# Graph network on one core: keys and values of the attention layer made by one-hot products in source order and kept as 4 KB units

### What is the reference?

```python
Q = (x @ WQ).reshape(N, H, dh)
K = (x @ WK).reshape(N, H, dh)
V = (x @ WV).reshape(N, H, dh)
Eh = (edge_attr @ WE).reshape(-1, H, dh)
score = K[src] * Q[dst] / jnp.sqrt(jnp.float32(dh)) * Eh
score = jnp.exp(jnp.clip(score.sum(-1, keepdims=True), -5.0, 5.0))
msg = V[src] * score
wV = jax.ops.segment_sum(msg, dst, num_segments=N)
Z = jax.ops.segment_sum(score, dst, num_segments=N)
h_attn = (wV / (Z + ATTN_EPS)).reshape(N, D)
```

### What does the change do?

The attention layer gets a row pass of its own, of way `"kv"`: keys and values of a group's 512 slots are made by one-hot products of 256 columns from three bf16 parts, evicted by ScalarE (128 x 1024) and stored in source order to `kv_units`, 4 KB a unit. The `attn` loop gathers 128 such units a group with one indirect DMA, into a ring of 8. The table `kv` is no longer written, and the query projection is made after the new pass. The parts are cut in ten pieces, with ScalarE copying the middle one. In the first `edges` pass a set's row load is asked for two sets ahead, at the end of a set, instead of one set ahead at its start; the first cuts are made in `metadata`, whose loads come in 4 pieces instead of 8.

```diff
--- before.py
+++ after.py
@@ -57,7 +57,7 @@
 SURE = E // GSLOTS
 GCOLS = -(-GROUPS // P)
 HB = 8
-PIECES = 8
+PIECES = 4
 PGROUPS = GROUPS // PIECES
 ATRIPS = GROUPS // RING
 SETS = GROUPS // RING
@@ -161,9 +161,10 @@
     do("add", NA, RE)
     do("layer_norm", NA, D, None, None, False, XT, None, False)
 
+    do("linear_nat", [(XT, "kv", 0)], 2 * D, None, AC, None)
+    do("attn_prep")
+    do("edges", "kv", 0)
     do("linear_nat", [(XT, "q", 0)], D, None, RE, None)
-    do("linear_nat", [(XT, "kv", 0)], 2 * D, None, AC, "kv")
-    do("attn_prep")
     do("attn")
     do("attend")
     do("norm_out", RE, HT, ACT.Identity, False)
@@ -243,7 +244,8 @@
         key_row = nc.dram_tensor("key_row", [E_PAD], U16).ap()
         dst_tile_row = nc.dram_tensor("dst_tile_row", [E_PAD], U8).ap()
         ea_units = nc.dram_tensor("ea_units", [UNITS, MSG_W], F32).ap()
-        table = {"out": A["out"], "kv": nc.dram_tensor("kv_table", [N, 2 * D], F32).ap()}
+        kv_units = nc.dram_tensor("kv_units", [UNITS + P, UNIT * 2 * D], F32).ap()
+        table = {"out": A["out"]}
 
         rec_units = rec.rearrange("(u j) w -> u (j w)", j=UNIT)
         rec_gpj = rec[0:SLOTS, :].rearrange("(g p j) w -> p g j w", p=P, j=UNIT)
...
@@ -417,7 +419,7 @@
         upper = big[:, :].bitcast(BF16).rearrange("p (n t) -> p n t", t=2)[:, :, 1]
         REST, LOW = HT * NODES_PAD - EARLY, AC * NODES_PAD - EARLY
         hots_t = onehot[:, :, :].bitcast(BF16)[:, :, 0:GSLOTS]
-        kv_r = part_of_big([P, RING, PER, 2 * D], NA * NODES_PAD)
+        kv_r = part_of_big([P, Q, PER, 2 * D], HT * NODES_PAD + BKT * SUMS_W)
         eh_r = part_of_big([P, RING, PER, D])
         node_f = weights[:, 0:GROUPS * UNIT]
         oht_r = weights[:, GROUPS * UNIT:GROUPS * UNIT + 2 * GSLOTS].rearrange("p (r k e) -> p r k e", r=2, k=PER)
...
@@ -461,7 +468,7 @@
         attn_ready, score_ready, exp_done = sem("attn_ready"), sem("score_ready"), sem("exp_done")
         q_hot, q_rows = sem("q_hot"), sem("q_rows")
         divided = sem("divided")
-        kv_in, eh_in = sems("kv_in"), sems("eh_in")
+        kv_in, eh_in = sems("kv_in", Q), sems("eh_in")
         attn_hot, attn_sums = sem("attn_hot"), sem("attn_sums")
         q_row_in = sems("q_row_in", Q)
         hidden_full, hidden_free = sem("hidden_full"), sem("hidden_free")
@@ -537,15 +544,27 @@
 
 
         SUM_D, SUM_S, NAT_D, NAT_S, ATT_D = range(5)
-        own = {"sum": ("s", NAT_S, "d", SUM_D), "msg": ("s", NAT_S, "d", SUM_D), "attr": ("d", NAT_D, "s", NAT_S)}
-        PASSES = ("sum",) * LAYERS + ("attr",) + ("msg",) * LAYERS
+        own = {"sum": ("s", NAT_S, "d", SUM_D), "msg": ("s", NAT_S, "d", SUM_D), "attr": ("d", NAT_D, "s", NAT_S),
+               "kv": ("s", NAT_S, "d", SUM_D)}
+        PASSES = ("sum",) * LAYERS + ("attr",) + ("msg",) * LAYERS + ("kv",)
+        KV_PASS = len(PASSES) - 1
+        KV_CUTS, KV_CUT_W = 10, NTILES // 10 * 2 * D
+
+        def kv_rest(k):
+            return slice(k % 3 * KV_CUT_W, (k % 3 + 1) * KV_CUT_W)
+
+        def kv_piece(k):
+            return slice(k * KV_CUT_W, (k + 1) * KV_CUT_W)
 
         unit_ring = gath[:, :, :].rearrange("p r (k f) -> p r k f", f=D)
+        kv_ring = flat_gath.rearrange("p (r j w) -> p r j w", j=UNIT, w=2 * D)
 
 
         def units_of(way, g):
             if way == "attr":
                 return rec[ds(g * GSLOTS, GSLOTS), AT_EA:AT_EA + D].rearrange("(p j) w -> p j w", j=UNIT)
+            if way == "kv":
+                return kv_units[ds(g * P, P), :].rearrange("p (j w) -> p j w", j=UNIT)
             return msg_units[ds(g * P, P), :].rearrange("p (j w) -> p j w", j=UNIT)
 
 
@@ -566,6 +585,8 @@
                              blank.rearrange("p j w -> p (j w)").unsqueeze(1)
                              .to_broadcast([P, GROUPS + 1 - SURE, UNIT * REC])).then_inc(tail_blank, 16)
                 sp.dma_start(msg_units[UNITS:UNITS + P, :].rearrange("p (j w) -> p j w", j=UNIT), blank[:, :, 0:D])\
+                  .then_inc(zeroed, 16)
+                sp.dma_start(kv_units[UNITS:UNITS + P, :].rearrange("p (j w) -> p j w", j=UNIT), blank[:, :, 0:2 * D])\
                   .then_inc(zeroed, 16)
 
             def prepare():
...
@@ -617,7 +638,7 @@
                           .then_inc(meta_loaded[k], 16)
                 sp.wait_ge(words_made, PIECES)
                 sp.dma_start(word_tab, words).then_inc(tab_out, 16)
-                sp.dma_start(T(XT), A["x_t"]).then_inc(src_in, 16)
+                sp.dma_start(T(XT), A["x_t"]).then_inc(loaded, 16)
                 sp.wait_ge(tab_out, 16)
                 sp.nop(nofuse=True).then_inc(stage_done, 1)
 
@@ -642,6 +663,7 @@
                     store_row(0, 0)
                     store_row(0, 1)
                     load_row(0, 0)
+                    load_row(0, 1)
                     for c in range(DROWS):
                         w_ = min(P, GROUPS * UNIT - c * P)
                         sp.wait_ge(nodes_kept, c + 1)
@@ -657,10 +679,11 @@
                             if n["edges"] == 0 and q % RING == 0:
                                 if not (last and k >= 2):
                                     store_row(i + (k + 2) // SETS_LAP, (k + 2) % SETS_LAP)
-                                if not (last and k >= 3):
-                                    load_row(i + (k + 1) // SETS_LAP, (k + 1) % SETS_LAP)
+                            if n["edges"] == 0 and q % RING == RING - 1 and not (last and k >= 2):
+                                load_row(i + (k + 2) // SETS_LAP, (k + 2) % SETS_LAP)
                             sp.wait_ge(evicted, base + g + 1)
-                            sp.dma_start(units_of(way, g), unit_ring[:, q, :, :]).then_inc(stored[q], 16)
+                            sp.dma_start(units_of(way, g), kv_ring[:, q % RING, :, :] if way == "kv" else unit_ring[:, q, :, :])\
+                              .then_inc(stored[q], 16)
                 laps(sp, TRIPS // 2, lap)
                 if n["edges"] == 0:
                     for k in range(2):
@@ -756,6 +779,8 @@
                 w = own[way][2]
                 base, laps_before = n["edges"] * GROUPS, n["edges"] * TRIPS
                 units = rec_units if way == "attr" else msg_units
+                if way == "kv":
+                    return
                 if n["edges"] == 0:
                     for s in range(SETS):
                         if s >= RING:
@@ -776,15 +801,15 @@
                         bass.IndirectOffsetOnAxis(ap=unit_at[w][:, g:g + 1], axis=0)).then_inc(gathered[q], 16)
 
             def attn(n):
+                for q in range(Q):
+                    pool.wait_ge(stored[q], 16 * TRIPS * len(PASSES))
                 for g in range(GROUPS):
-                    q = g % RING
-                    if g >= RING:
-                        pool.wait_ge(attn_ready, g - RING + 1)
-                    for k in range(PER):
-                        pool.indirect_dma_start(
-                            kv_r[:, q, k, :], None, table["kv"],
-                            bass.IndirectOffsetOnAxis(ap=src_at[:, g * PER + k:g * PER + k + 1], axis=0))\
-                            .then_inc(kv_in[q], 16)
+                    q = g % Q
+                    if g >= Q:
+                        pool.wait_ge(attn_ready, g - Q + 1)
+                    pool.indirect_dma_start(
+                        kv_r[:, q, :, :].rearrange("p k w -> p (k w)"), None, kv_units,
+                        bass.IndirectOffsetOnAxis(ap=unit_at["d"][:, g:g + 1], axis=0)).then_inc(kv_in[q], 16)
 
             walk(pool, setup=setup, scatter=scatter, edges=edges, attn=attn)
 
@@ -897,14 +922,26 @@
                         pe.wait_ge(row_hot, base + g + 1)
                         if not (first and q < RING):
                             pe.wait_ge(evicted, base + g - RING + 1)
-                        for j in range(UNIT):
+                        for j in range(UNIT if way == "kv" else 0):
+                            for t, piece in enumerate((upper[0:NT, ds(at_[q] * 2 + AC * NODES_PAD, 2 * D)],
+                                                       kv_mid[0:NT, ds(at_[q] * 2, 2 * D)],
+                                                       kv_low[0:NT, ds(at_[q] * 2, 2 * D)])):
+                                ins = pe.matmul(ps[:, 2 * r + j // 2, j % 2 * 2 * D:(j % 2 + 1) * 2 * D],
+                                                hots_t[0:NT, r, j * P:(j + 1) * P], piece, start=t == 0, stop=t == 2)
+                        for j in range(0 if way == "kv" else UNIT):
                             c = slice(j * P, (j + 1) * P)
                             for b in (NA * NODES_PAD, REST, LOW):
                                 ins = pe.matmul(ps[:, r, c], hots_t[0:NT, r, c], upper[0:NT, ds(at_[q] + b, D)],
                                                 start=b == NA * NODES_PAD, stop=b == LOW)
                         ins.then_inc(rows_mm, 1)
-                pe.wait_ge(low_cut, FIFTHS * (n["edges"] + 1))
+                if way == "kv":
```

(99 more changed lines are left out.)

### What does the profiler show before the change?

How to read it: one execution, slowest core, us unless ns; L and a number is a source line. 1 busy time by engine, 2 the same in 40 slices (tenths; PEclk the granted TensorE clock), 3 DMA queues, 4 the chain that set the end, 5 groups by cost and what they waited for, 6 DMA issues and landing times.

```text
span 11231.4 us, 236927 instructions
## 1 busy us (share of the span) xinstructions
PE 7654.4 (68%) x62215; PEld 6618.8 (59%) x62216; DVE 7126.5 (63%) x17124; ACT 3598.1 (32%) x7653; POOL 4759.5 (42%) x4704
## 2 busy tenths in 40 slices
PE   4689893667776877773898777777777765444444
PEld 3466662566765766762677766767667654444443
DVE  7566662345756656556565688787787875544545
ACT  0122221310602404204601635535446342333333
POOL 0676763555053161350053063261450635656563
PEclk7555556788888998996999998999999987666665
DMA  8666665365674864850797796896886955444456
GB/s 330 179 192 189 194 189 95 138 230 148 238 243 124 323 183 169 290 151 12 224 389 295 267 327 230 306 332 220 314 298 244 323 198 138 130 126 130 126 130 81
DMA packets 1645820, 2370.94 MB, mean 211 GB/s; under 512 B 415268, under 2 KB 945031, under 8 KB 1645275
## 3 DMA queue, kind: packets, MB, share of 16 engines
q1 hardware_dynamic: 1191614, 1275.19, 34.7%
q0 software_dynamic: 318912, 1049.03, 28.9%
q10 hardware_dynamic: 135133, 44.86, 1.7%
HBM read 1484.68 MB, written 955.08 MB: 217 GB/s over the span
## 4 chain that ended last, share of the span: by engine, by line
PE 21%; issue 11%; DVE 7%; another core or an unknown queue 7%; ACT 3%; SPq 2%; DMA 1%; DVEq 1%; POOL 0%; ACTq 0%; POOLq 0%
PE ps L903 8%; PE ps L925 7%; PE ps L922 4%; SPq L663 2%; DVE gath L1657 1%; DVE gath L1728 1%; ACT gath L1195 1%; ACT gath L1158 1%; PE ps L943 1%; DVE heads L1732 1%; DVEq L533 0%; DVE gath L1722 0%; PE ps L935 0%; ACT onehot L1205 0%
## 5 line engine op out<-in xcount | busy, mean ns | idle before, releaser
L774 POOL DMA_INDIRECT gath<-msg_units,unit_at_d x2176 | 2151.9, 989 | 3614.8 <-DMA msg_units<-gath 2391.7
L925 PE MATMUL ps<-onehot,gath 128*128 128x125 f32 x17408 | 2506.3, 300 | 976.4 <-issue 393.4
L925 PEld LDWEIGHTS ps<-onehot,gath 128*128 128x128 f32 x17408 | 2260.4, 208 | 1222.3 <-issue 924.4
L903 PE MATMUL ps<-big,onehot 125*128 x29376 | 2029.5, 227 | 428.1 <-ACT gath L1158 215.7
L903 PEld LDWEIGHTS ps<-big,onehot 125*128 125x128 bf16 x29376 | 1877.2, 100 | 582.0 <-issue 528.9
L1158 ACT ACTIVATE gath<-ps 128x512 f32<-128x512 f32 x2448 | 1420.2, 597 | 1056.7 <-PE ps L903 690.1
L1607 DVE TENSOR_SCALAR onehot<-row_b,part 125x512 bf16<-125x512 uint8 x2448 | 1132.4, 482 | 936.0 <-PE ps L903 643.5
L1650 DVE TENSOR_TENSOR onehot<-ps,node_d 128x500 f32<-128x500 f32 x2176 | 1461.2, 672 | 178.7 <-issue 158.8
L784 POOL DMA_INDIRECT big<-kv_table,src_at x1088 | 1073.5, 987 | 896.5 <-DVE gath L1743 429.5
L750 POOL DMA_INDIRECT rec<-big,idx_ring x832 | 963.0, 1157 | 427.6 <-issue 346.6
L1669 DVE TENSOR_TENSOR big<-big,ps 128x125 f32 x2176 | 607.0, 279 | 783.5 <-PE ps L925 723.8
(11 more groups left out here) (255 smaller groups left out, 8804.4 us busy)
## 6 DMA issues: line engine op xcount, KB each, us to landing
msg_units<-gath SPq DMA_DIRECT2D x2176, 256.0 KB
big<-ea_units SPq DMA_DIRECT2D x1088, 256.0 KB
ea_units<-rec SPq DMA_DIRECT2D x16, 4352.0 KB
rec<-gath SPq DMA_DIRECT2D x272, 256.0 KB
big<-rec SPq DMA_DIRECT2D x272, 256.0 KB
big<-in_attr_t SPq DMA_DIRECT2D x208, 256.0 KB
rec<-big SPq DMA_DIRECT2D x1, 43296.0 KB, 152.0
gath<-msg_units,unit_at_d POOLq DMA_INDIRECT x2176
```

The lines of the kernel that those rows point to most:

```text
L774: pool.indirect_dma_start(att_slot(q) if way == "attr" else gath[:, q, :], None, units, bass.IndirectOffsetOnAxis(ap=unit_at[w][:, g:g + 1 ...
L903: ins = pe.matmul(ps[:, r, c], hots_t[0:NT, r, c], upper[0:NT, ds(at_[q] + b, D)], start=b == NA * NODES_PAD, stop=b == LOW)
L925: ins = pe.matmul(ps[:, RING + r, 0:NT], unit_ring[:, q, j, :], hots[:, r, j, :], start=j == 0, stop=j == UNIT - 1)
```

### How long did it take before?

| | us |
|---|---|
| time, median of 3 runs | 11267.74 (11263.18 to 11270.58) |
| profiled execution, its own time | 11233.09 |
| span of the profiled execution | 11231.4 |
| TensorE busy | 7654.4 (68%) |
| VectorE busy | 7126.5 (63%) |
| GpSimd busy | 4759.5 (42%) |
| ScalarE busy | 3598.1 (32%) |
| attention loop, first to last gather | 9304.4 to 11119.1 |
| mean granted TensorE clock | 0.802 of full speed |

### What did the forecast say?

GpSimd's four gathers a group and VectorE's standstills were taken to bound the attention loop, not arithmetic. Terms -765 + 460 + 35 - 6 - 80 - 30, about -385 us, gave 10880 us, range 10650 to 11120.

### Faster or slower?

Run time went down by 4.9%.

The changed kernel took 10712.28 us (median of 4 runs, 10698.42 to 10722.14) against 11269.16 us before (median of 4 runs, 11263.18 to 11277.00) on the same chip: ratio 0.9505, 95% interval 0.9488 to 0.9521.

The account below looks back on a forecast made before the run.

Parts of the forecast that it names:

- Four gathers pin the loop, and VectorE stands still until they end: Attention loop: four gathers cost about 5 us a group, VectorE stands still 11.38 us per four groups; 6.7 us a group.
- The packets and the ring do not matter: Attention loop: not stated; the sum gave one gather of 4 KB units a group minus 765 us, with no term for either.
- VectorE's 3.35 us become the floor, 3.9 us with an allowance: Attention loop: VectorE's 3.35 us a group, 3.9 with transfers and leftover stalls; 1060 us in all, minus 765.
- The new row pass costs 1.7 us a group: Added row pass: twelve products of 256 columns and a 512 KB store take 1.5 to 1.7 us; plus 460 us.
- TensorE may fall to half clock in the new pass: New row pass, adverse case: 2.7 us a group, plus 735 us; slower overall had chance 0.08.
- that forecast of a bad outcome: Whole kernel: standstills stay with every fourth attention group (saving only 220), TensorE at half clock; about 11700 us, slower 0.08.
- Cuts under the metadata's loads save 30 us: Before the first row pass: cuts moved under the metadata's loads save about 30 us.
- Row loads two sets ahead save 80 us: First row pass: asking two sets ahead brings a group from 1.8 to about 1.5 us; minus 80 us.
- the first pass, its start and the cuts: First pass minus 80 us, cuts under metadata's loads minus 30, ten cuts ahead of the new row pass plus 35.

### Why was the prediction right, and where its terms were off?

**Main cause.** The kernel went from 11269.16 to 10712.28 us, because its attention loop lost far more than the new row pass added (370.7 us). The loop went from 1819.6 to 971.3 us because GpSimd issues one gather instruction a group instead of four. With four instructions a group put back into the changed kernel the loop takes 1806 to 1809 us: as four gathers of 1 KB rows with a ring of 4 or of 8 groups, or as one gather of 4 KB units and three gathers of 4 bytes a partition with a ring of 8. With one it takes 967 to 971 us, with a ring of 4 or of 8; with two, 979 us.

**"Four gathers pin the loop, and VectorE stands still until they end": right.** Before, sixteen gathers ran back to back for 20 us, then GpSimd waited 6.38 us; VectorE did four groups in 15 us and stood for 11.38 us. The prediction took the standstills as something that goes with the unbroken row of gathers, without a reason for them. The runs fit that: two instructions a group leave GpSimd a pause in every group, and 5.9 us of unnamed waits are left in VectorE's product with the queries, against 637.3 us before.

**"The packets and the ring do not matter": not said, but assumed in the sum, and shown.** Going back to four gathers of 1 KB rows, and adding three tiny gathers behind the one of 4 KB units, ended 4.6 us apart (11559.97 and 11555.37 us), and the changed kernel with a ring of 4 took 10718.55 us against 10712.28 us with one of 8.

**"VectorE's 3.35 us become the floor, 3.9 us with an allowance": direction right, allowance too large.** Groups follow each other every 3.33 us in the timeline and every 3.57 us on average (971.3 / 272). No standstill was left to allow for, and VectorE waited 60.6 us in all before its product with the queries, so the term was -848.3 us instead of -765.

**"The new row pass costs 1.7 us a group": mis-sized.** It took 1.37 us (370.7 / 271), +370.7 us instead of +460. Its costliest groups between 9250 and 9620 us:

```profile
L929 PE MATMUL ps<-big,onehot 125*128 x3232 | 362.8, 273 | 4.3 <-issue 3.4
...
L1199 ACT ACTIVATE gath<-ps 128x1024 f32<-128x1024 f32 x270 | 276.6, 1025 | 91.5 <-PE ps L929 89.8 <-DMA kv_units<-gath 1.7
```

TensorE is without gaps (4.3 us idle), so twelve products of 256 columns take 1.37 us, 114 ns each; a group of twelve products of 128 columns had taken 0.87 us, with TensorE busy 88% of it. Twice the columns cost 1.6 times the time of a group (1.8 times the busy time, 112 ns a product against 64). And the new pass moved 386 to 390 GB/s with stores of 4 KB a partition, where the old one had moved 305 with stores of 2 KB at a DMA share of 0.81: the forecast had taken that rate for a limit.

**"TensorE may fall to half clock in the new pass": did not happen.** The granted clock was 1.00 from 9249 us to the end of the pass, with TensorE busy 99% of the time. The other half of that forecast of a bad outcome, standstills that stay with every fourth group and leave a saving of only 220 us, did not happen either, and was not worked out right: four groups of 3.35 us and 11.38 us come to 24.8 us, which would have saved about 140 us.

**"Cuts under the metadata's loads save 30 us": the step that failed.** The first eviction came only 6.6 us earlier. The five cuts before the first pass take 14.67 us, not 30: each is two subtractions of 1.5 us. And moving them ahead made TensorE ready earlier without a use. The timelines of the old and of the changed kernel show it:

```profile
1801.63 14.67 DVE L482 TENSOR_TENSOR big<-big 125x1280 f32<-125x1280 f32 x10
...
1826.62 3.84 PE L903 MATMUL ps<-big,onehot 125*128 x36
...
1840.49 0.60 ACT L1158 ACTIVATE gath<-ps 128x512 f32<-128x512 f32 x1 [13.29 <-remote]
```

```profile
1816.94 4.09 PE L934 MATMUL ps<-big,onehot 125*128 x36
...
1833.89 2.06 ACT L1205 ACTIVATE gath<-ps 128x512 f32<-128x512 f32 x4 [16.26 <-remote]
```

In the changed kernel the products of three groups had ended at 1818.48, 1819.76 and 1821.04 us, and the trace records their increments of the semaphore at 1833.86, 1833.99 and 1834.12 us, 13 to 15 us later; the first eviction started at 1833.89 us. In both kernels it comes 39 us after the first word gather (1801.5 to 1840.5 us before, 1794.6 to 1833.9 us after): the same kind of standstill, around GpSimd's opening run of word gathers. The 6.6 us are no more than the 6.9 us by which that run began earlier. No run undoes the move of the cuts, or the 4 metadata pieces, alone.

**"Row loads two sets ahead save 80 us": about right.** The first row pass is 62.2 us shorter between the two traces, and undoing the row loads alone cost about 85 us on the other chip: 77.3 us more than the run with one tiny gather added, whose loop is itself 8 us longer.

Altogether the forecast took the loop 83 us and the new pass 89 us too dear, and the first pass, its start and the cuts 45 us too cheap: 128 us net. About 9 us more lie between the stages, and the profiled execution before lay some 35 us under the median of its kernel. Together that is about 170 us, and 10712 us lies 168 us under the forecast of 10880 us, inside the range of 10650 to 11120 us. The path was right; its two largest terms both erred to the dear side.

**What stays open.** What VectorE and ScalarE wait for in the standstills can be read from the traces; why it comes so late is not settled. They wait for TensorE: the traces have the end of each product and, for most, the moment at which its increment of the semaphore is recorded. In the old attention loop (9320 to 11100 us) half of the 226 recorded increments of the query products came more than 9.6 us after the last such product had ended, and a tenth more than 12.9 us. In the loop of the changed kernel all 263 came within 0.02 us. With one tiny gather added, three of 263 came more than 1 us late; with three, a tenth more than 13.6 us. In the first row pass of the old kernel, while GpSimd gathers words, half came more than 0.67 us late and a tenth more than 3.3 us; in the next row pass, where GpSimd issues nothing, 0.01 us. The recorded increments of VectorE and ScalarE came within 0.02 us in both attention loops.

The standstill of the old loop near 9960 us, for example: the last two query products ended at 9951.01 and 9954.34 us, two increments are recorded at 9966.79 and 9966.97 us, and VectorE started at 9966.81 us. ScalarE, on an increment of TensorE's other products, resumed 0.2 us later. In between SyncE needed 0.70 us for single instructions, where its medians over the loop are 0.48 us (L688) and 0.57 us (L701):

```profile
9953.73 0.61 PE L935 MATMUL ps<-big,weights 125*128 x4
...
9954.60 0.70 SPq L688 DMA_DIRECT2D row_b<-node_row_d  x1
...
9958.35 0.70 SPq L701 DMA_DIRECT2D big<-rec  x1
...
9961.84 0.70 SPq L688 DMA_DIRECT2D row_b<-node_row_d  x1
...
9967.00 1.27 ACT L1205 ACTIVATE onehot<-iota,weights 128x125 f32<-128x125 f32 x4 [13.01 <-remote]
```

So VectorE and ScalarE stand still for increments of TensorE that come late during unbroken indirect DMAs. Whether the increments are held up or TensorE's own instructions are, no run here tells: the ends of products are modelled, and in the changed kernel's opening run of word gathers TensorE began single products of 0.27 us only every 2.1 to 2.8 us, from 1822.63 to 1832.45 us, waiting for nothing that the trace names.

### What carries over to other kernels?

Count GpSimd's indirect DMA instructions for each step of a loop: here each took about 1 us plus 0.3 us of issue, whether it moved 512 bytes or 512 KB, so arrange data so that one instruction fetches what a step needs. If they fill GpSimd without a pause, expect more than their own pace: here 5.0 us of gathers made a step of 6.7 us, while 2.5 us of them beside 3.35 us of VectorE's work cost almost nothing; three instructions a step were not tried. A row pass of 371 us that made one gather do the work of four paid for itself twice over.

### What did the runs show of the hardware?

- The time of a gather instruction hardly depends on the bytes: in the run with three tiny gathers 0.94 to 1.45 us for 128 units of 4 KB (median 0.94), 0.94 to 1.48 us for 128 words of 4 bytes (median 0.95). The Trainium skill ("DMA: Bandwidth & Descriptors", section "SWDGE vs HWDGE vs iDMA") says that for DMAs issued from GpSimd a program on its cores computes the descriptors; a time that is the same for 128 addresses of 4 bytes and of 4 KB agrees with that; no run varies the number of addresses.
- In the same run the 365 tiny gathers during which VectorE stood still took 0.94 to 0.95 us, and those during which it worked up to 1.48 us. The Trainium skill ("SBUF — State Buffer", section "SBUF: two separate sides") says that GpSimd cannot write its descriptors while some VectorE operations hold a port that both share. The direction agrees; it would slow the gathers, and here it was VectorE and ScalarE that stood.
- Unbroken indirect DMAs on GpSimd went with standstills of VectorE, ScalarE and TensorE together, in the old attention loop mostly 10 to 12 us on VectorE and 12 to 14 us on ScalarE. They ended 1 to 4 us after GpSimd paused.
- In these stretches TensorE's increments of semaphores were recorded up to 13.5 us after its last product in the old attention loop, and within 0.02 us in the changed one, where GpSimd pauses in each group.
- A row pass with stores of 4 KB a partition moved 386 GB/s over 350 us at a DMA share of 0.96, one with stores of 2 KB 305 GB/s at 0.81, where TensorE was busy 88% of the time.
